# Fetching the last pass's factors inside that pass, moving its sums to VectorE, eight staging slots, and the projection weights in two loads

**Profile.** How to read it: one execution, slowest core, us unless ns; L and a number is a source line. 1 busy time by engine, 2 the same in 40 slices (tenths; PEclk the granted TensorE clock), 3 DMA queues, 4 the chain that set the end, 5 groups by cost and what they waited for, 6 DMA issues and landing times.

```text
span 1756.1 us, 26361 instructions; the slowest of 8 cores (1728.2 to 1756.1 us)
## 1 busy us (share of the span) xinstructions
PE 1648.1 (94%) x7348; PEld 842.6 (48%) x7348; DVE 1205.2 (69%) x1828; ACT 666.3 (38%) x901; POOL 622.1 (35%) x574
## 2 busy tenths in 40 slices
PE   6999999998869899999999999999999999999975
PEld 4777766663324344444444444444444444444432
DVE  1387777774884789676768667676767767666653
ACT  1266678885432122323323332323233232333231
POOL 1000089405759545432323242332324152332312
PEclk9788899999989999999999999999999999999998
DMA  9979369975786769888787978879798978887781
GB/s 287 299 232 271 127 188 302 289 253 171 192 227 148 213 145 270 201 222 259 208 235 190 245 204 240 206 221 260 199 239 191 248 212 228 226 213 221 175 259 64
DMA packets 296633, 385.39 MB, mean 219 GB/s; under 512 B 175920, under 2 KB 192176, under 8 KB 295472
## 3 DMA queue, kind: packets, MB, share of 16 engines
q1 hardware_dynamic: 294768, 365.38, 75.9%
q0 software_dynamic: 1728, 18.35, 3.3%
HBM read 297.67 MB, written 46.14 MB: 196 GB/s over the span
## 4 chain that ended last, share of the span: by engine, by line
PE 83%; DVE 4%; issue 4%; DMA 4%; ACT 2%; POOL 2%; SPq 1%; DVEq 0%; ACTq 0%; POOLq 0%
PE ps_y L1604 21%; PE ps_a L1662 18%; PE ps_m L1631 15%; PE ps_a L1631 8%; PE ps_m L1424 3%; PE ps_a L1620 3%; PE ps_a L1528 3%; PE ps_a L1530 3%; PE ps_y L1505 3%; PE ps_y L1511 3%; DMA dring<-dwd 1%; PE ps_a L1477 1%; DMA wst<-wuT 1%; PE ps_a L1487 1%; DMA xts<-xT 1%
## 5 line engine op out<-in xcount | busy, mean ns | idle before, releaser
L1631 PE MATMUL ps_m<-wu,xqA 128*128 128x512 fp8e4 x1360 | 345.9, 383 | 14.4 <-DVE h L949 14.4
L1333 ACT COPY sgb<-ps_a 128x512 f32<-128x512 f32 x156 | 91.6, 587 | 496.0 <-PE ps_a L1662 495.8
L1604 PE MATMUL ps_y<-dring,hs 128*128 128x512 fp8e4 x960 | 248.5, 380 | 25.5 <-ACT dX L1342 15.9
L784 DVE TENSOR_REDUCE mpar<-ps_m 128x1 f32<-128x512 f32 x256 | 172.4, 688 | 99.2 <-PE ps_m L1424 93.5
L964 DVE TENSOR_TENSOR sgb<-ps_a,sgb 128x512 f32<-128x512 f32 x156 | 107.4, 689 | 169.9 <-ACT sgb L1333 112.8
L1631 PEld LDWEIGHTS ps_m<-wu,xqA 128*128 128x128 f16 x1360 | 132.8, 98 | 178.6 <-issue 23.4
L652 POOL TENSOR_TENSOR hs<-hqT 128x512 f16<-128x512 f16 x60 | 68.7, 1176 | 415.4 <-DMA hqT<-hf 415.2
L1604 PE MATMUL ps_y<-dring,hqT 128*128 128x512 fp8e4 x720 | 185.6, 381 | 2.8 <-DMA dring<-dwd 2.8
L1326 ACT ACTIVATE sgb<-sgb,sgu 128x512 f32<-128x512 f32 x156 | 113.1, 725 | 162.1 <-DVE sgb L964 161.9
L1631 PE MATMUL ps_a<-wu,xqA 128*128 128x512 fp8e4 x688 | 173.6, 381 | 0.0
L954 DVE TENSOR_REDUCE hmx<-h 128x1 f32<-128x1024 f32 x128 | 156.2, 1220 | 13.9 <-DVE h L949 0.9
(11 more groups left out here) (165 smaller groups left out, 2693.0 us busy)
## 6 DMA issues: line engine op xcount, KB each, us to landing
dring<-dwd SPq DMA_DIRECT2D x426, 256.0 KB, 5.1
tring<-tgd SPq DMA_DIRECT2D x52, 768.0 KB, 7.6
wst<-wdT SPq DMA_DIRECT2D x52, 512.0 KB, 7.8
wst<-wgT SPq DMA_DIRECT2D x48, 512.0 KB, 7.4
wst<-wuT SPq DMA_DIRECT2D x48, 512.0 KB, 7.0
xp<-x SPq DMA_DIRECT2D x32, 512.0 KB, 8.4
x1d<-xp SPq DMA_DIRECT2D x32, 512.0 KB, 5.6
xr<-x1d SPq DMA_DIRECT2D x30, 512.0 KB, 7.1
```

The costliest lines, as they stand in the source:

```text
L784: v.tensor_reduce(mpar[:, c, q:q + 1], ps_m[:, b, :], AX.X, ALU.max).then_inc(sm["mxr"], 1)
L1333: s.copy(sgb[j][:], bank).then_inc(sm["ga"], 1)
L1604: m = pe.matmul((y0, y1, y0, y1, y0, y1, y0)[i], lhs, w[:, k % 4, :], start=(k == 0 and i in (0, 1, 3)), stop=(k == 15 and i in (1, 5, 6)) ...
L1631: m = pe.matmul(u_bank[i % 3], xqA[p % 2][:, t, ic, :], wu8[:, ic, half(g, n)], start=(ic == 0), stop=(ic == NHC - 1))
```

**Old kernel.**

| what | us |
|---|---|
| median of 3 runs (lowest to highest) | 1746.05 (1743.88 to 1768.77) |
| the profiled execution, its own time | 1757.61 |
| its span on the slowest core (core 5) | 1756.1 |
| granted TensorE clock of that core | 0.964 |

**Task.**

```python
def attn(x, mask, w_q, w_k, w_v, w_o):          # one head of 128
    q, k, v = x @ w_q, x @ w_k, x @ w_v
    A = softmax(q @ k.T / sqrt(128))
    return ((A @ v) * mask) @ w_o
def weight_quant(w):                             # ternary, one scale for a matrix
    scale = 1.0 / clip(mean(abs(w)), 1e-5)
    return clip(round(w * scale), -1, 1) / scale
def act_quant(x):                                # 8 bits, one scale for a token
    scale = 127.0 / clip(max(abs(x), axis=-1), 1e-5)
    return clip(round(x * scale), -128, 127) / scale
def ffn(x, w_gate, w_up, w_down):                # 1024 -> 4096 -> 1024
    g = silu(act_quant(x) @ weight_quant(w_gate).T)
    u = act_quant(x) @ weight_quant(w_up).T
    return act_quant(g * u) @ weight_quant(w_down).T
x = layernorm(x + attn(x, ...))
x = layernorm(x + ffn(x, ...))
```

**Modification.** The projection weights lie in memory as k, q, v; k is loaded ahead of the first tokens and q and v behind them. The staging of the feed-forward weights, and the loads of `w_o` and the mask, begin when the fourth block of tokens is in instead of the third. There are eight `ksl` slots instead of four (k = 0 to 7 have one each, 8 to 15 use the first four again); the stores to `dwd` have other places in the queue, and the third sum of a group is made by VectorE in the next group. The first 16 last pieces lie in the columns of `wu8` whose last use is over; 12 of them are issued in groups 1 to 3 of the last pass, and the ten others one behind each piece from the fourth on. `hsz` 2 and 3 are made by VectorE instead of GpSimd. ScalarE copies product 0 of the last pass before it normalizes pass 14, not after it, and VectorE makes `down_11` between the two `post_bn`. In pass 3 the first eight places for down matmuls stay empty, and `down_c11` and `d_copy` stand where they do in the other passes.

```diff
@@ -157,6 +157,14 @@
+def k_slot(k):
+    return k if k < 8 else k % 4
+
+
+def k_uses(k):
+    return 1 if k < 8 else k // 4
+
+
 def g_done(p, g, i):
@@ -175,6 +183,9 @@
         for _z in range(_nz):
+            if (_p, _g) == (P0, 0) and _z < 8:
+                D_NUM[(_p, _g, _z)] = 0
+                continue
             _on = (_g, _z) >= ((2, 0) if _p == 1 else (1, 8)) 
@@ -247,7 +258,7 @@
     wof = at("wof", 184, [P, D], F32)
-    wqkv = at("wqkv", 188, [P, NHC, 3 * DH], F32R)
+    wqkv = at("wqkv", 188, [P, 3, NHC, DH], F32R)
     vt = at("vt", 200, [P, 512], F32R)
@@ -257,10 +268,10 @@
     hsz = at("hsz", 16, [P, 4, NOC // 2, P], F16)
-    dlast = [at("dlast%d" % i, 32 + 2 * i if i < 16 else 76 + 2 * (i - 16), [P, 4, 512], F8)
-             for i in range(22)]
+    dtail = [at("dtail%d" % i, 76 + 2 * i, [P, 4, 512], F8) for i in range(6)]
     identh = at("identh", 204.5, [P, P], F16)
-    ksl = [at("ksl%d" % i, 96 + 4 * i, [P, 8, 512], F8) for i in range(4)]
+    ksl = [at("ksl%d" % i, 96 + 4 * i if i < 4 else 128 + 4 * i, [P, 8, 512], F8)
+           for i in range(8)]
     dring = [at("dring%d" % i, 64 + 2 * i, [P, 4, 512], F8) for i in range(DR)]
@@ -322,6 +333,12 @@
+    def dlast(j):
+        if j >= 16:
+            return dtail[j - 16][:]
+        g, a, n = j // 4, j % 4 // 2, j % 2
+        return wu8[:, 4 * a:4 * a + 4, half(g, n)]
+
     def rows(t, c):
@@ -427,7 +441,7 @@
             sy.dma_start(out=dwd[:, :, k * 512:(k + 1) * 512].rearrange("i p n -> p i n"),
-                         in_=ksl[k % 4][:, 0:7, :]).then_inc(sm["dw%d" % (k % 4)], 16)
+                         in_=ksl[k_slot(k)][:, 0:7, :]).then_inc(sm["dw%d" % k_slot(k)], 16)
@@ -442,18 +456,18 @@
             if c < 4:
-                for s in range(4):
-                    sy.wait_ge(sm["dw%d" % s], 16 * (c + 1))
+                for k in range(4 * c, 4 * c + 4):
+                    sy.wait_ge(sm["dw%d" % k_slot(k)], 16 * k_uses(k))
             sy.dma_start(out=dring[c % DR][:], in_=dwd[i, :, a * 2048:(a + 1) * 2048]
...
             i, a = divmod(j, 4)
-            if j == 0:
-                sy.wait_ge(sm["ud"], 16 * NP)
+            if j % 4 == 0 and j < 16:
+                sy.wait_ge(sm["ud"], 16 * (NP - 1) + j + 4)
             if j == 16:
                 sy.wait_ge(sm["gd"], g_done(NP - 1, 3, 6))
-            sy.dma_start(out=dlast[j][:], in_=dwd[i, :, a * 2048:(a + 1) * 2048]
+            sy.dma_start(out=dlast(j), in_=dwd[i, :, a * 2048:(a + 1) * 2048]
                          ).then_inc(sm["dz%d" % j], 16)
@@ -468,7 +482,10 @@
-        sy.wait_ge(sm["ldx2"], 32)
+        sy.wait_ge(sm["ldx3"], 32)
+        with nc.allow_non_contiguous_dma(reason="128 values"):
+            sy.dma_start(out=maski[:], in_=mask).then_inc(sm["ldo"], 16)
+        sy.dma_start(out=wof[:], in_=w_o).then_inc(sm["ldo"], 16)
         n_ld = 0
@@ -526,19 +543,21 @@
                         k = ks.pop(0)
-                        made.append(((4 * p + g + i // 5, (i + 3) % 8), k))
+                        made.append(((4 * p + g + i // 3, (6, 1, 5)[i // 2]), k))
                         for m in LOAD_AT.get(k, ()):
...
                             d_piece(c)
+                    if p == NP - 1 and g >= 1 and 2 <= i < 6:
+                        d_last(4 * (g - 1) + i - 2)
                     for c in PIECE_AT.get((p, g, i), ()):
...
                         n_d = c + 1
-        n_z = 0
+        n_z = 12
         for c in range(n_d, 28 * (NP - 1)):
             d_piece(c)
-            for _ in range(1 + c % 2):
+            if c >= n_d + 3 and n_z < 22:
                 d_last(n_z)
@@ -556,10 +575,12 @@
-        gp.dma_start(out=wqkv[:], in_=w_qkv).then_inc(sm["ldw"], 16)
+        gp.dma_start(out=wqkv[:, 0, :, :], in_=w_qkv[:, 0, :, :]).then_inc(sm["ldk"], 16)
         for a in range(4):
...
                          ).then_inc(sm["lx%d" % a], 16)
+        gp.dma_start(out=wqkv[:, 1:3, :, :], in_=w_qkv[:, 1:3, :, :]
+                     ).then_inc(sm["ldqv"], 16)
         for sb in range(1, NXT):
@@ -646,7 +667,7 @@
                 for s in range(4):
-                    gp.wait_ge(sm["dw%d" % s], 64)
+                    gp.wait_ge(sm["dw%d" % s], 48)
             for a in range(4):
@@ -663,20 +684,6 @@
                                  ALU.subtract).then_inc(sm["sh"], 1)
-
-        def h_last_sums():
-            gp.wait_ge(sm["te"], 12)
-            gp.wait_ge(sm["tv"], 4)
-            n = 16 * (NP - 1)
-            gp.wait_ge(sm["sh"], n + 8)
-            for a in range(4):
-                k = slice(4 * a, 4 * a + 4)
-                gp.tensor_tensor(hsz[:, 2, k, :], hqTz[:, 0, k, :], hqTz[:, 1, k, :],
-                                 ALU.subtract).then_inc(sm["sh"], 1)
-            for a in range(4):
-                k = slice(4 * a, 4 * a + 4)
-                gp.tensor_tensor(hsz[:, 3, k, :], hqTz[:, 0, 16 + 4 * a:20 + 4 * a, :],
-                                 hsz[:, 1, k, :], ALU.subtract).then_inc(sm["sh"], 1)
@@ -743,7 +750,6 @@
                     g_third(((2, 1), (2, 2), (2, 3), (3, 0)).index((p, g)))
-        h_last_sums()
         rstd(1)
@@ -923,6 +929,9 @@
                     v.wait_ge(sm["th%d" % t], 16 * p)
+                elif t == 0:
+                    for s in range(4, 8):
+                        v.wait_ge(sm["dw%d" % s], 16)
                 v.tensor_scalar(hf[:, t, :], h[:, t, :], hs[:, 3, t:t + 1], MAG16,
@@ -1042,7 +1051,7 @@
             if q >= 0:
-                if (g, n) == (0, 0) and p != P0:
+                if (g, n) == (0, 0):
                     down_c11(q)
@@ -1087,11 +1096,10 @@
             v.tensor_copy(identh[:], identf[:]).then_inc(sm["idh"], 1)
+            late = []
             for p in range(NP):
...
                     ks = list(KG.get((p, g), ()))
-                    if (p, g) == (P0, 0):
-                        down_c11(p - 2)
                     if g == 0 and p >= 1:
@@ -1103,8 +1111,8 @@
                     between(p, g, 2)
-                    if ks:
-                        k_sums(ks.pop(0))
+                    if late:
+                        k_sums(late.pop(0))
                     if p >= P0:
@@ -1117,6 +1125,7 @@
                         k_sums(ks.pop(0))
+                    late = ks
             h_quant(NP - 1)
@@ -1143,10 +1152,19 @@
             post_bn(NP - 2, 0)
+            q = NP - 1
+            down_11(q)
             post_bn(NP - 2, 1)
             mid(1)
-            q = NP - 1
-            down_11(q)
+            for a in range(4):
+                k = slice(4 * a, 4 * a + 4)
+                v.tensor_tensor(hsz[:, 2, k, :], hqTz[:, 0, k, :], hqTz[:, 1, k, :],
+                                ALU.subtract).then_inc(sm["sh"], 1)
+            for a in range(4):
+                k = slice(4 * a, 4 * a + 4)
+                v.wait_ge(sm["sh"], n + 4 + a + 1)
+                v.tensor_tensor(hsz[:, 3, k, :], hqTz[:, 0, 16 + 4 * a:20 + 4 * a, :],
+                                hsz[:, 1, k, :], ALU.subtract).then_inc(sm["sh"], 1)
             down_c11(q)
@@ -1309,11 +1326,11 @@
-            if k >= 4:
-                s.wait_ge(sm["dw%d" % (k % 4)], 16 * (k // 4))
-            else:
+            if k >= 8:
+                s.wait_ge(sm["dw%d" % k_slot(k)], 16 * k_uses(k) - 16)
+            elif k < 4:
                 s.wait_ge(sm["qs%d" % k], 32)
-            b = ksl[k % 4]
+            b = ksl[k_slot(k)]
             for n, dst in ((0, b[:, 0:8:7, :]), (1, b[:, 1:7:5, :])):
@@ -1368,8 +1385,6 @@
                     d_copy(p - 1, g - 2)
-                if (p, g) == (P0, 0):
-                    d_copy(p - 2, 3)
                 if g == 2 and p < NP - 1:
@@ -1377,7 +1392,7 @@
                 silu(p, g, 0, sgb[0][:])
-                if g == 0 and p > P0:
+                if g == 0:
                     d_copy(p - 2, 3)
@@ -1402,8 +1417,9 @@
             turn_copy(n)
+        d_copy(q, 0)
         norm(1, xr, "ov")
-        for n in range(4):
+        for n in range(1, 4):
             d_copy(q, n)
@@ -1457,7 +1473,7 @@
         pe.wait_ge(sm["cst"], 6)
-        pe.wait_ge(sm["ldw"], 16)
+        pe.wait_ge(sm["ldk"], 16)
         for sb in range(NQB):
@@ -1590,7 +1608,7 @@
                 if q == NP - 1 and z < 88:
-                    w = dlast[z // 4]
+                    w = dlast(z // 4)
                 elif q == NP - 1:
```

More of the change, by code:

```diff
@@ L188 @@
 MX_AT = [2, 2, 3, 2, 2, 3, 2, 2, 3, 2, 2, 3, 2, 2, 0, 0]
-SEMS = ["idn", "cst", "zr", "ldw", "ldo", "ldm",
+SEMS = ["idn", "cst", "zr", "ldk", "ldqv", "ldo",
         "pq", "pk", "pv", "pvt", "eq", "ek", "ev", "evt",
@@ L201 @@
 SEMS += ["lx%d" % i for i in range(4)]
-SEMS += ["dw%d" % i for i in range(4)]
+SEMS += ["dw%d" % i for i in range(8)]
 SEMS += ["ds%d" % i for i in range(DR)]
@@ L214, in build_program @@
     x = nc.dram_tensor("x", [S, D], F32, kind="ExternalInput").ap()
-    w_qkv = nc.dram_tensor("w_qkv", [P, NHC, 3 * DH], F32R, kind="ExternalInput").ap()
```

(20 more changed lines are left out.)

**Estimate beforehand.** TensorE was taken to bound the kernel nearly everywhere, so gains come only where it stands still. The terms 9 + 2 + 6 + 3 + 1 = 21 us gave 1725 us, with a range of 1713 to 1738 us.

**Outcome.** Run time went down by 0.62%.

| | before | after |
|---|---|---|
| median of 26 runs (lowest) | 1745.46 us (1741.64) | 1734.52 us (1731.38) |
| the profiled execution, its own time | 1757.61 us | 1731.38 us |
| its span on the slowest core | 1756.1 us | 1729.6 us |
| granted TensorE clock of that core | 0.964 | 0.983 |

The ratio of after to before is 0.9938, with a 95% interval of 0.9921 to 0.9954: the kernel is 10.8 us faster (0.0062 of 1745.46). The spans of the two profiled executions differ by 26.5 us, which is more than the medians do: two cores of the one before ran the projections and part of the attention at a granted clock of about 0.8 (0.79 from 40 to 100 us, 0.81 from 100 to 200 us) and came to the first up product some 20 us late, as a pair of neighbouring cores does in some executions of other kernels too. Stage lengths are therefore compared as medians over the eight cores.

The account below looks back on a forecast made before the run.

Parts of the forecast that it names:

- The wait ahead of product 2 of the last pass: Tail, 10.8 us wait for ScalarE's copy behind its normalization: copying first, with the sums on VectorE, removes it, gaining 9 us.
- the low clock behind it: Tail, after the pause ahead of product 2: 2 us more gained from the lower clock that follows it.
- that new wait: Tail: the copy of product 2, now behind the normalization (2.38 us), may give back about 2 us.
- The ring's waits between the turns: Tail: the turns wait 9.6 us for dring pieces; moving twelve of 22 last loads into the last pass gains 6 us.
- Pass 3: Fourth feed-forward pass: the forecast sum holds no term for it, neither gain nor loss.
- Passes 0 and 1: First two feed-forward passes: TensorE waits 14.4 us for VectorE's products behind its ksl sums; 3 us counted as gain.
- GpSimd still paces the slots: Passes 0 and 1: given as a reason why only 3 us of the 14.4 us of waits were counted.
- The start: Start of the kernel: 16.5 us of waits on token loads hardly shrink; 1 us gain, nothing for the later staging.

**Why the time fell by half of what was forecast.**

The kernel became 10.8 us faster where 21 us were forecast. The main cause of the gain is the tail behind the last up product, 17.2 us shorter. The main cause of the missing half is pass 3, 7.1 us longer, which the prediction had not counted at all; besides it, the first three passes lost 2 to 3 us where 3 us of gain were forecast.

- **The wait ahead of product 2 of the last pass: right.** The prediction said that ScalarE's copy of product 0 stood behind a normalization that waited for GpSimd's sums, and put 9 us on the wait and 2 us on the low clock behind it. With only the copy moved ahead, the sums given to VectorE and its sum of product 1 made earlier, the kernel before lost 12.8 us of its tail (78.4 to 65.6 us) and took 0.9933 of its time, as little as with the whole change (0.9938). 11.0 us of this is the wait; products 2 and 3 gave 1.7 us, which is 2.1 us of clock less a new wait of 0.5 us ahead of product 4. The prediction had feared 2 us for that new wait. The parts of the edit do different things: the copy's order takes away the wait ahead of product 2 (with the normalization put first again, and VectorE's sum of product 1 behind its statistics, the kernel after had a tail 7.2 us longer), and the place of the sums decides when product 4 begins (with the sums back on GpSimd 4.9 us longer, and no wait ahead of product 2). The prediction had held that both together remove the one wait.
- **The ring's waits between the turns: right.** Forecast 6 us. With the early last pieces alone the tail lost 5.4 us, and the kernel took 0.9966 of its time. The pass in which twelve of them are fetched stayed at 68.8 us, so the loads cost nothing there.
- **Pass 3: missed.** The prediction's sum has no term for it: it passed over the empty places and the moved copy, as if an edit that only shifts matmuls within a pass were free. The step that failed is the list of what the change moves onto the path. In group 0 of pass 3 VectorE is late, since it makes the last gate sums and then quantizes two tiles, in 5.76 us on the slowest core and 5.67 us before. Before the change TensorE had 16 down matmuls (3.5 us) to do there, and waited 1.6 us for a gate sum and 0.8 us at the next output projection (medians of the cores). Without them it waited 4.1 and 2.8 us; on the slowest core 5.5 and 3.1 us, and there it restarted at a granted clock of 0.50. With this part alone undone, pass 3 fell from 87.0 to 80.3 us and the kernel took 0.991 of the kernel before instead of 0.9938. With only the matmuls put back it took 83.8 us: half of the cost is the copy, which now stands behind the quantization.
- **Passes 0 and 1: missed.** Forecast 3 us of gain from eight slots; passes 0 to 2 together became 2 to 3 us longer, with 257.8 us as the median of the cores before and 260.9 after. TensorE's waits for VectorE's products did fall, from 14.3 to 10.8 us (medians of the cores). But the down product can't begin before the last of the 16 slots is stored, and that came no sooner: counted from the first gate product of pass 0, the last store was issued after 114.9 us before and 115.7 us after, and the first down matmul ran after 120.8 and 123.4 us. TensorE waited there, 6.4 us instead of 2.1, and its waits for VectorE between the output projections rose from 17.6 to 18.7 us. The prediction said that GpSimd still paces the slots. At the last one the trace shows otherwise: GpSimd's part was done 10 us before the store, which was issued right behind VectorE's sum, both before (509.4 against 519.7 us on the slowest core) and after (489.1 against 499.2 us). What an earlier place for that sum would give was not tried, nor the eight slots by themselves.
- **The start: no gain shows.** Forecast 1 us. The first matmuls began 5.2 us earlier (9.1 instead of 14.3 us, medians), and it was waited for again, 1.7 to 3.7 us of it at the q weights. The table's 1.7 us come from two cores of the profiled execution before that ran at the low clock. Two kernels that begin exactly as the kernel before does came to the first up product after 382.5 and 382.4 us, and the kernel after came to it after 382.8.

So the sum of the table, 11.2 us, is close to the measured 10.8 us in part by luck. With 17.2 us from the tail, none from the start, 7.1 us lost in pass 3 and 2 to 3 us in the passes before, 7 to 8 us are left, at the lower end of the interval of the measured gain (8.0 to 13.8 us) or just under it. The remainder is not placed. The profiles are single executions, and the time is that of the slowest core alone, whichever it is.

The Trainium skill's GPSIMD Engine Reference, section Engine selection, puts elementwise work with two inputs on VectorE, as about twice as fast there. Here the same four sums of 128x512 fp16 values took 4.48 us on GpSimd and 1.43 us on VectorE, 3.1 times as fast; the direction agrees, and the measurement decides the size.

**What to carry to other kernels.**

Where an engine copies a partial sum out and also does work of a later stage, put the copy first: it frees the accumulator, and what only waits for statistics can follow. Filler matmuls (here the down products of an earlier pass, put between the others) beside a busy VectorE are cover, not surplus; before taking them out or moving them, look at what the next matmul would wait for. Leave a change of schedule that isn't needed out of a change that is: the three edits of the tail alone took as little time as all of it together. A wait that shrinks is a gain only if the next common event moves too: here the last store came no sooner, and the saved time was waited for in front of it. And before a difference of 1 or 2 us between two profiles is put down to a change, look at the same stretch in a kernel that doesn't have the change.

**What the runs showed of the hardware.**

- A pause can cost more than its length. Behind a pause of 10.8 us, 16 matmuls took 5.72 us instead of 3.62; behind one of 5.0 us, 5.57 us; behind one of 4.4 us, 24 took 6.99 us instead of 5.34; behind one of 5.55 us in pass 3, four took 1.87 us instead of 1.03. The granted clock had fallen to the lower of its two levels (1.2 of 2.4 GHz) for part of it: it was 0.50 from 1725 to 1730 us behind the first of these pauses, and 0.50 from 659 to 664 us behind the last. Behind one of 3.4 us, 16 took 3.61 us, and behind one of 2.7 us, 24 took 5.34 us, with no loss.
- VectorE and GpSimd slowed each other in pass 3. On one core of the kernel before they worked one after the other: GpSimd's four subtractions on the gate weights took 4.70 us, and VectorE's quantization behind them 4.62 us. Side by side, on the slowest core of the kernel after, they took 8.35 and 5.76 us. This isn't the change's doing, as six of the eight cores of the kernel before show it too (8.74 and 5.67 us on the slowest). The Trainium skill's page SBUF — State Buffer, section on its two separate sides, says that these two engines share a pair of ports, which one instruction holds to its end while the other waits, where VectorE's instruction is in a mode that uses two ports, or has two inputs in SBUF while GpSimd's reads SBUF. The times agree with it; no run shows which instruction held the ports.
- The 12 early pieces, 3 MB, raised the busy share of the DMA engines from 0.55 to 0.84 between 30 and 15 us ahead of the last up product (medians of the cores), and the pass kept its 68.8 us.
